# Attention of layer 1: weights split and a context tile loaded during layer 0's mixture, and a new order of the tile pipeline

### Which function is being tuned?

```python
# x: 32 x 32 x 512 (1,024 rows), ctx: 32 x 257 x 512
x = x + L0_xattn(layernorm(x), ctx, ctx, mask, ...)
x = x + L0_attn(layernorm(x), ...)
x = x + L0_ffn(layernorm(x), ...)            # mixture of 8 experts, top 2
x = x + L1_xattn(layernorm(x), ctx, ctx)     # the change acts from here ...
x = x + L1_attn(layernorm(x), Wq, Wk, Wv, Wo)
x = x + L1_ffn(layernorm(x), ...)            # ... to the router of this mixture

def L1_xattn(qm, km, vm):                    # linear in the context, softmax over the features
    qkm = einsum('bqd,bkd->bqk', qm, km) / sqrt(512)
    return softmax(einsum('bqk,bkd->bqd', qkm, vm), axis=-1)

def L1_attn(x, Wq, Wk, Wv, Wo):              # 2 query heads of 128, one key and value head, causal
    k, v = rope(x @ Wk.T), x @ Wv.T
    q = rope(einsum('btd,hkd->bhtk', x, Wq))
    w = softmax(causal(q @ k.T * 128 ** -0.5))
    return concat_heads(w @ v) @ Wo.T
```

### Which lines change?

- The input object of layer 1 now holds the split weights `wqkvh` and `wqkvl`. The raw weights are loaded into the ring buffer through which layer 0's mixture streams its experts, once the last piece of it is split, and DVE splits them behind the mixture's last split.
- The same ring buffer is the first context tile's buffer: its batches 2 and 3 are loaded behind the transposed context, batches 0 and 1 after the split has read the raw weights. The layer's own queue no longer starts with that tile.
- ACT makes the high part of `wo` in period -1. The low part stays on POOL.
- Per period, the sums and the transposed heads of tile j-2 stand ahead of the projections of tile j-1 and of the context product of tile j, and the output projection ahead of the logits. On DVE, `heads(j-2)` stands ahead of the mixture's norm and the rotation; `norm0(j+2)` goes from before the rotation to between `feature_max(j)` and `feature_softmax(j)`.
- The copy of `v` goes from DVE to ACT. `XT0` takes bank 7, and the tail is ordered anew.

```diff
+            if inputs:
+                sp.wait_ge(split, PIECES * E)
+                inputs.load(sp)
...
+            if inputs:
+                inputs.split_weights(dve)
...
+        self.wqkvh, self.wqkvl = sb("wqkvh", [P, K, 4 * HS], F32R), sb("wqkvl", [P, K, 4 * HS], F32R)
+        self.stage = sb("stage", [P, NB, 2, D])
+        self.raw = self.stage[:, 0:2].rearrange("p a b n -> p (a b n)")
...
+        for b in (2, 3):
+            self.load_ctxn0(sp, b)
+        sp.wait_ge(self.weights_split, 1)
+        for b in (0, 1):
+            self.load_ctxn0(sp, b)
+
+    def split_weights(self, dve):
+        high, low = (w[:].rearrange("p k n -> p (k n)") for w in (self.wqkvh, self.wqkvl))
+        dve.wait_ge(self.raw_in, 16)
+        dve.tensor_copy(high, self.raw)
+        dve.drain()
+        dve.tensor_tensor(low, self.raw, high.bitcast(F32), ALU.subtract).then_inc(self.weights_split, 1)
...
-        ORDER = (("LS", 0), ("XT1", 1), ("PTT", 2), ("XT0", -1), ("LT", 0), ("QKV", 1), ("ROWST", 3), ("PV", 2), ("LO", 0),
-                 ("OT", 2), ("RT", 1), ("LG", 3), ("WO", 2), ("SC", 1))
+        ORDER = (("LS", 0), ("XT0", -1), ("XT1", 1), ("PTT", 2), ("LT", 0), ("PV", 2), ("QKV", 1), ("ROWST", 3), ("OT", 2),
+                 ("LO", 0), ("RT", 1), ("WO", 2), ("LG", 3), ("SC", 1))
...
-            load_ctxn(0)
             load_ctxn(1)
...
# POOL, period 0
-                    for i, (low, raw, high) in enumerate(((wqkvl, wqkv, wqkvh), (wol, wo, woh))):
-                        pool.wait_ge(w_high, i + 2)
-                        pool.tensor_tensor(low[:], raw[:], high[:].bitcast(F32), ALU.subtract).then_inc(w_low, 1)
+                    pool.wait_ge(w_high, 2)
+                    pool.tensor_tensor(wol[:], wo[:], woh[:].bitcast(F32), ALU.subtract).then_inc(w_low, 1)
...
# DVE, a period
                 if is_tile(j - 1):
                     low_x(j - 1)
+                if is_tile(j - 2):
+                    heads(j - 2)
                 if is_tile(j - 3):
                     variance(2, j - 3)
                     normed(2, j - 3, core.rows[:, j - 3, :])
+                if is_tile(j - 1):
+                    rotate(j - 1)
+                if is_tile(j - 2):
+                    low_o(j - 2)
+                if is_tile(j):
+                    feature_max(j)
                 if is_tile(j + 2):
                     norm0(j + 2)
-                if is_tile(j - 1):
-                    rotate(j - 1)
-                if is_tile(j - 2):
-                    heads(j - 2)
-                if is_tile(j):
-                    feature_max(j)
-                if is_tile(j - 2):
-                    low_o(j - 2)
                 if is_tile(j):
                     feature_softmax(j)
...
# ACT
-                if j == 0:
-                    act.activation(flat(wqkvh[:]), flat(wqkv[:]), ACT.Copy).then_inc(w_high, 1)
                     act.activation(flat(woh[:]), flat(wo[:]), ACT.Copy).then_inc(w_high, 1)
...
# PE, a period: scores(j), x_T(0, j+1), x_T(1, j-1), exps_T(j-2), scores_T(j), sums(j-2), qkv(j-1), rows_T(j-3),
#               heads_T(j-2), linear(j), rotated_T(j-1), out(j-2), logits(j-3), head_scores(j-1)
```

More of the change, by code:

```diff
@@ L1162, in _, with phase_mixture @@
             logits(T - 1)
-def phase_mixture(nc, core, n, F, biased, eps, scale, prefetch=None, out=None):
+def phase_mixture(nc, core, n, F, biased, eps, scale, inputs=None, out=None):
     A, tab, probs, x = core.A, core.tab, core.probs, core.x
@@ L1206, in phase_mixture @@
         w2h, w2l = sb("w2h", [P, NF, D], F32R), sb("w2l", [P, NF, D], F32R)
-        stage = sb("stage", [P, RING, HALF, 512])
+        stage = inputs.stage if inputs else sb("stage", [P, RING, HALF, 512])
         xh, xl = sb("xh", [P, K, P], F32R), sb("xl", [P, K, P], F32R)
@@ L1312, in _ @@
                 loads(e, False)
-            if prefetch:
-                prefetch(sp)
+            if inputs:
+                sp.wait_ge(split, PIECES * E)
+                inputs.load(sp)
             sp.wait_ge(y_added, 16 * (ST - 1))
@@ L1681, in __init__ @@
     def __init__(self, nc, ctx, A):
-        sb = lambda name, shape: ctx.enter_context(nc.sbuf_tensor("l1_" + name, shape, F32))
+        sb = lambda name, shape, dt=F32: ctx.enter_context(nc.sbuf_tensor("l1_" + name, shape, dt))
         sem = semaphores(nc, ctx, "l1in_")
         self.A = A
-        self.wqkv, self.wo, self.rw = sb("wqkv", [P, K, 4 * HS]), sb("wo", [P, 2, D]), sb("rw", [P, K, E])
+        self.wqkvh, self.wqkvl = sb("wqkvh", [P, K, 4 * HS], F32R), sb("wqkvl", [P, K, 4 * HS], F32R)
+        self.wo, self.rw = sb("wo", [P, 2, D]), sb("rw", [P, K, E])
         self.ctxl = sb("ctxl", [3 * B, D])
         self.ctxT = sb("ctxT", [P, 2, NB, K, SKP])
-        self.weights_in = sem("weights_in")
+        self.stage = sb("stage", [P, NB, 2, D])
+        self.raw = self.stage[:, 0:2].rearrange("p a b n -> p (a b n)")
+        self.raw_in, self.weights_split = sem("raw_in"), sem("weights_split")
+        self.weights_in, self.ctxn0_in = sem("weights_in"), sem("ctxn0_in")
         self.ctxT_in = [[sem(f"ctxT_in{e}{b}") for b in range(NB)] for e in range(2)]
@@ L1694, in load_ctxT, with load_ctxn0 @@
                      .rearrange("a p n -> p (a n)").rearrange("p (k n) -> p k n", k=K)).then_inc(self.ctxT_in[e][b], 16)
+    def load_ctxn0(self, sp, b):
+        sp.dma_start(self.stage[:, b], self.A["ctx"][b:b + 1, 0:2 * P, :].rearrange("a (k p) d -> p (a k) d", p=P))\
+          .then_inc(self.ctxn0_in, 16)
     def load(self, sp):
-        for t, a in ((self.wqkv, "wqkv1"), (self.wo, "wo1"), (self.rw, "rw1")):
+        sp.dma_start(self.raw.rearrange("p (k n) -> p k n", k=K), self.A["wqkv1"].rearrange("(k p) n -> p k n", p=P))\
+          .then_inc(self.raw_in, 16)
+        for t, a in ((self.wo, "wo1"), (self.rw, "rw1")):
             sp.dma_start(t[:], self.A[a].rearrange("(k p) n -> p k n", p=P)).then_inc(self.weights_in, 16)
@@ L1719, in phase_layer1 @@
         flat = lambda a: a.rearrange("p k n -> p (k n)")
-        wqkv, wo, rw, ctxl = inputs.wqkv, inputs.wo, inputs.rw, inputs.ctxl
+        wqkvh, wqkvl, wo, rw, ctxl = inputs.wqkvh, inputs.wqkvl, inputs.wo, inputs.rw, inputs.ctxl
         third = sb("ctxT2", [P, NB, K, SKP])
         ctxT = [inputs.ctxT[:, 0], inputs.ctxT[:, 1], third[:]]
-        ctxn = [sb(f"ctxn{n}", [P, NB, 2, D]) for n in range(FAR_N)]
+        ctxn = [inputs.stage] + [sb(f"ctxn{n}", [P, NB, 2, D]) for n in range(1, FAR_N)]
         mhalf = sb("mhalf", [P, 1])
         stats, mv, veps, rstd = ([sb(f"{a}{n}", [P, w]) for n in range(3)] for a, w in (("stats", 6), ("mv", 2), ("veps", 1), ("rstd", 1)))
-        wqkvh, wqkvl, woh, wol = (sb(n, shape, F32R) for n, shape in (("wqkvh", [P, K, 4 * HS]), ("wqkvl", [P, K, 4 * HS]),
-                                                                     ("woh", [P, 2, D]), ("wol", [P, 2, D])))
+        woh, wol = sb("woh", [P, 2, D], F32R), sb("wol", [P, 2, D], F32R)
         xn, xT0 = [sb(f"xn{n}", [P, D]) for n in range(2)], sb("xT0", [P, K, P])
@@ L1746, in phase_layer1 @@
         weights_in = inputs.weights_in
-        WEIGHTS = 16 * 6
-        ctxT_in, ctxn_in = [sem(f"ctxT_in{t}") for t in range(T)], [sem(f"ctxn_in{t}") for t in range(T)]
+        WEIGHTS = 16 * 5
+        ctxT_in, ctxn_in = [sem(f"ctxT_in{t}") for t in range(T)], [inputs.ctxn0_in] + [sem(f"ctxn_in{t}") for t in range(1, T)]
         mhalf_set, rows_stored = sem("mhalf_set"), sem("rows_stored")
@@ L1755, in phase_layer1 @@
         w_high, w_low, xh_ready, oh_ready, last_split = (sem(a) for a in ("w_high", "w_low", "xh_ready", "oh_ready", "last_split"))
-        BANK = {"LS": 0, "XT1": 1, "PTT": 2, "LT": 3, "XT0": 4, "QKV": 6, "PV": 2, "LO": 7, "OT": 1,
-                "RT": 3, "SC": 4, "WO": 6}
-        ORDER = (("LS", 0), ("XT1", 1), ("PTT", 2), ("XT0", -1), ("LT", 0), ("QKV", 1), ("ROWST", 3), ("PV", 2), ("LO", 0),
-                 ("OT", 2), ("RT", 1), ("LG", 3), ("WO", 2), ("SC", 1))
+        BANK = {"LS": 0, "XT0": 7, "XT1": 1, "PTT": 2, "LT": 3, "PV": 2, "QKV": 6, "OT": 1, "LO": 7,
+                "RT": 3, "WO": 6, "SC": 4}
+        ORDER = (("LS", 0), ("XT0", -1), ("XT1", 1), ("PTT", 2), ("LT", 0), ("PV", 2), ("QKV", 1), ("ROWST", 3), ("OT", 2),
+                 ("LO", 0), ("RT", 1), ("WO", 2), ("LG", 3), ("SC", 1))
         EARLY = 3
-        TAIL = (("XT1", 7), ("PTT", 6), ("ROWST", 3), ("QKV", 7), ("PV", 6), ("LG", 3), ("RT", 7), ("OT", 6), ("ROWST", 4),
-                ("SC", 7), ("WO", 6), ("LG", 4), ("PTT", 7), ("ROWST", 5), ("PV", 7), ("LG", 5), ("OT", 7), ("WO", 7),
-                ("ROWST", 6), ("LG", 6), ("ROWST", 7), ("LG", 7))
+        TAIL = (("XT1", 7), ("PTT", 6), ("ROWST", 3), ("PV", 6), ("QKV", 7), ("OT", 6), ("LG", 3), ("RT", 7), ("WO", 6),
+                ("ROWST", 4), ("SC", 7), ("LG", 4), ("ROWST", 5), ("PTT", 7), ("LG", 5), ("PV", 7), ("ROWST", 6), ("OT", 7),
+                ("LG", 6), ("WO", 7), ("ROWST", 7), ("LG", 7))
         PERIODS = range(-1, T)
```

(72 more changed lines are left out.)

### What does the profiler show before the change?

One profiled execution on the slowest core, in us unless ns is written; L12 is line 12 of the kernel. 1 busy time (PEld: TensorE's weight loads), 2 busy tenths in 40 slices (PEclk: granted clock), 3 DMA queues, 4 the chain that ended last, 5 costly groups with the idle time before them and its releaser, 6 DMA issues. The chain is left out here.

```text
span 1856.3 us, 39153 instructions
## 1 busy us (share of the span) xinstructions
PE 1724.9 (93%) x15100; PEld 1359.1 (73%) x15101; DVE 969.1 (52%) x1588; ACT 642.1 (35%) x1343; POOL 519.0 (28%) x401
## 2 busy tenths in 40 slices
PE   6999999999987999779999986885999999999998
PEld 5777777777755788558888764564888888888886
DVE  2444444344445777457547515777263874748801
ACT  2333333333333111134555433332333333333332
POOL 1111111111102110025655532101443443333432
PEclk9999999999997999779999998996999999999999
DMA  7301111111003000056556729606343663645513
GB/s 255 98 24 46 45 45 34 45 34 34 23 1 129 9 15 15 21 199 181 160 150 190 250 76 399 247 24 210 97 136 105 198 194 100 193 125 187 175 23 102
DMA packets 115867, 213.24 MB, mean 115 GB/s; under 512 B 9128, under 2 KB 30248, under 8 KB 115776
## 3 DMA queue, kind: packets, MB, share of 16 engines
q1 hardware_dynamic: 105760, 188.34, 29.7%
q0 software_dynamic: 10016, 23.60, 6.2%
HBM read 189.03 MB, written 22.87 MB: 114 GB/s over the span
## 5 line engine op out<-in xcount | busy, mean ns | idle before, releaser
L1514 POOL TENSOR_TENSOR x_hl<-rows,x_hh 128x512 fp32r<-128x512 f32 x138 | 192.2, 1393 | 262.8 <-ACT x_hh L1556 261.8
L1653 PE MATMUL x_YP<-x_w2l,x_hh 128*128 128x512 f32 x552 | 228.7, 414 | 1.4 <-DVE x_w2l L1444 0.6
L1623 PE MATMUL x_HP<-x_w1l,x_xh 128*128 128x512 f32 x552 | 222.9, 404 | 1.6 <-ACT x_xh L1531 0.8
L1624 PE MATMUL x_HP<-x_w1h,x_xh 128*128 128x512 f32 x552 | 218.3, 395 | 0.0
L1654 PE MATMUL x_YP<-x_w2h,x_hh 128*128 128x512 f32 x552 | 216.8, 393 | 0.0
L1442 DVE CAST x_w1h<-x_stage 128x1024 fp32r<-128x1024 f32 x88 | 99.7, 1133 | 223.8 <-PE x_HP L1628 221.6
L1541 ACT ACTIVATE rows<-x_HP 128x512 f32<-128x512 f32 x138 | 82.7, 600 | 373.3 <-PE x_HP L1628 372.5
L298 POOL TENSOR_TENSOR c_ctxl<-c_raw,c_ctxh 128x1024 fp32r<-128x1024 f32 x30 | 71.2, 2375 | 387.1 <-ACT c_ctxh L454 387.1
L1628 PE MATMUL x_HP<-x_w1h,x_xl 128*128 128x512 f32 x552 | 149.5, 393 | 0.0
L1657 PE MATMUL x_YP<-x_w2h,x_hl 128*128 128x512 f32 x552 | 148.5, 391 | 0.0
L476 ACT ACTIVATE c_sm<-c_sm,c_nmax 128x257 f32<-128x257 f32 x128 | 64.1, 503 | 208.9 <-DVE c_nmax L405 208.9
(11 more groups left out here) (393 smaller groups left out, 3298.2 us busy)
## 6 DMA issues: line engine op xcount, KB each, us to landing
x_stage<-in_w SPq DMA_DIRECT2D x192, 512.0 KB, 4.0
l_ctxT<-in_ctxT SPq DMA_DIRECT2D x32, 516.0 KB, 11.2
c_raw<-in_ctxT SPq DMA_DIRECT2D x32, 512.0 KB, 3.8
l_ctxn<-in_ctx SPq DMA_DIRECT2D x32, 512.0 KB, 7.5
c_maskt<-in_mask SPq DMA_DIRECT2D x8, 514.0 KB, 4.4
rows_out<-rows SPq DMA_DIRECT2D x16, 256.0 KB, 2.0
sums<-x SPq DMA_DIRECT2D x2, 2048.0 KB, 12.5
x<-sums SPq DMA_DIRECT2D x16, 256.0 KB, 4.5
```

The costliest lines, as they stand in the source:

```text
L1514: pool.tensor_tensor(hl[:, 4 * c:4 * c + 4, :].rearrange("p k n -> p (k n)"), g[c % 2], hh[:, 4 * c:4 * c + 4, :].rearrange("p k n -> p (k ...
L1623: pe.matmul(HP[:, c % 2, :], xh[:, k, :], w1l[:, k, cols], start=(k == 0), stop=False)
L1624: pe.matmul(HP[:, c % 2, :], xh[:, k, :], w1h[:, k, cols], start=False, stop=False)
L1653: pe.matmul(YP[:, 0, :], hh[:, k, :], w2l[:, k, :], start=(k == 0), stop=False)
```

### What were the times without the change?

| what | value |
|---|---|
| time, median of 3 runs | 1858.52 us (1856.36 to 1867.75) |
| profiled execution | 1858.11 us, span 1856.3 us |
| PE busy | 1724.9 us, 93% of the span |
| DVE / ACT / POOL busy | 52% / 35% / 28% |
| layer 1's attention: first PE work to last | 1113.81 to 1260.7 us |
| stretch 1120 to 1140 us | PE busy 8.18 of 20 us, granted clock 0.74, 400 GB/s |
| stretch 1140 to 1160 us | PE busy 17.36 us, DVE busy 14.10 us, granted clock 1.00 |
| stretch 1220 to 1240 us | PE busy 16.85 us, DVE busy 15.40 us, 14 GB/s |

### Faster or slower?

The kernel needs nearly the same time, 0.46% more.

| | before | after |
|---|---|---|
| time, median of 13 runs each | 1861.15 us (1856.36 to 1867.75) | 1870.23 us (1867.71 to 1873.45) |
| ratio | 1 | 1.0046, 95% interval 1.0036 to 1.0055 |
| profiled execution, span | 1856.3 us | 1868.4 us |
| layer 1's attention, from its first POOL instruction to the maximum of the router's logits | 1111.2 to 1261.0: 149.8 us | 1113.3 to 1273.2: 159.9 us |
| PE busy, granted clock in that stretch | 118.33 us, 0.88 | 128.21 us, 0.85 |

The change made the kernel 0.46% slower. Of the 12.1 us between the two spans, 10.1 us lie in layer 1's attention. The rest stood ahead of it: layer 0's mixture began at 786.7 us before and at 790.0 us after, and took 324.5 and 323.3 us.

The account below looks back on a forecast made before the run. PE runs layer 1's attention (147 of 1856 us) but waits for DVE at its start and at late norms; 5.6 us gained, some 2 us lost, small returns: 3 to 8 us faster, 1853 us, range 1846 to 1860.

Parts of the forecast that it names:

- The start: Layer 1's attention start: without POOL's 4.56 us weight split, PE goes on at about 1130.8 instead of 1136.4 us, 5.6 us gained.
- The loads in the mixture: Layer 0's mixture: the earlier loads of weights and first context tile hide there; no separate time was given.
- the price of the norm in the periods: Periods after the start: about 1.8 us more in each of 1 and 2, 1.4 less in 3, nothing net in 4 to 7.
- The remark that fewer stops may keep the clock up: PE in layer 1's attention: fewer stops may keep its clock up; no size was given.
- The tail: End of layer 1's attention, after the last period: its time stays within 1 us.
- The prediction's strongest way to the other side: Six periods with the norm: its 2.46 us lands whole on each, 14.8 us against 5.6 and 1.8 gained, about 1866 us.

### Why was the prediction wrong?

The forecast was 1853 us, 3 to 8 us faster, reckoned from a median of 1858.52 us; the kernel became 9.1 us slower (1861.15 to 1870.23). TensorE, VectorE and GpSimd are PE, DVE and POOL in the profile; period j is the one in which tile j has its context scores.

**The main cause.** The change puts the first norm of tile j+2 on DVE between the maximum and the softmax of tile j's features. That is the leg from the context product to the normed rows that TensorE transposes next, so TensorE stands still for 1.2 to 2.6 us in each of periods 2 to 6, and most of these periods' projections then run at half clock or begin at it. With this one call put back ahead of the rotation, the changed kernel took 1858.96 instead of 1870.23 us; moved alone, in a kernel that has only the early loads, it took the time from 1853.11 to 1863.02 us. About 10 to 11 us, more than the whole loss, hang on the place of that norm. How they are made up differs: with the call put back in the changed kernel, 9.0 of the 12.4 us by which the layer got shorter in the profile were TensorE's busy time (128.21 to 119.24), the same matmuls running faster; with the call moved alone, waits were the larger part (4.4 of 7.5 us).

**The start was right.** The prediction counted 5.6 us gained at the layer's start, because POOL's split of 4.56 us no longer holds up the root of tile 2's norm. TensorE began the transposes of tile 0's normed rows 5.7 us earlier in the layer. With the early loads alone, in the old order, it was 7.6 us at that point and 8.9 us at the end (1853.11 against 1862.02 us), since the norm ends there before the feature maximum can start.

**The loads in the mixture were right.** They were said to hide there. The mixture took 324.5 us before and 323.3 us after.

**The step that failed: the price of the norm in the periods.** The prediction saw the leg and said 1.8 us more in each of periods 1 and 2, 1.4 us less in period 3, and nothing net in periods 4 to 7, some 2 us in all. The changed kernel lost 11.2 us between the context scores of tile 2 and the transposes of tile 7's normed rows. Of these, 4.9 us are time in which TensorE stood still (10.6 us before, 15.5 after), so the waits were counted too low; periods 6 and 7, said to lose nothing, wait 2.4 us more for normed rows (the 1.14 us of period 7 stand in a leg without the moved norm, and stayed at 1.13 us when the norm was put back). The other 6.3 us are the same work at a lower clock (busy 78.03 us before, 84.28 after), and for that the prediction had no term at all. In the period behind the scores of tile 2 TensorE stood still for 2.58 us and came back with short transposes; the granted clock fell from 1.00 to 0.50 at about 1149 us and returned at 1156 us, so that that period's projections took about 630 ns a matmul instead of about 390. That period grew from 12.7 to 17.8 us. In the kernel before, the wait of 1.76 us for the heads stood ahead of the output projection, which has six matmuls of 128x512 to be slowed; the new wait stands ahead of the projections, which have twelve. Waits of that size did not always bring the clock down: with the norm moved alone, three of four waits of 2.0 to 2.5 us left the projections behind them at about 400 ns a matmul. What decides it stays open.

That the clock is a part of its own is shown by a run that left the norm where the change put it: with eight matmuls whose result is thrown away put on TensorE ahead of each wait, in place of standing still, the changed kernel took 1862.13 us, 8.1 us less. The layer's mean granted clock rose from 0.85 to 0.93, and the projections' median fell from 628 to 399 ns. The Trainium skill, page "TensorE: Matmul & The Clock Gate", section "HAM oscillation — how this bites in real kernels", describes a kernel in which a wait for DMA at every tile makes each tile start at half clock. The trace agrees in part, for waits on VectorE: of the seven projections after tile 0's, those of tiles 1, 4, 5 and 7 ran mostly at about 630 ns a matmul. Those of tiles 3 and 6 ran at about 400 ns behind waits of 1.20 and 1.14 us, and those of tile 2 did so from the third matmul on, behind 2.03 us.

**The remark that fewer stops may keep the clock up failed with it.** Six waits for normed rows and five for the heads became ten for normed rows, so there were hardly fewer stops, and the layer's clock was 0.85 against 0.88.

**The tail was mis-sized.** It was said to stay within 1 us, and it grew from 25.3 to 29.9 us (tile 7's transposes to the last maximum). With the lists of the tail put back alone, the kernel took 1867.09 us, 3.1 us less. The changed tail lets the logits of tile 6 go ahead of tile 7's output projection, 1.85 us at half clock, on the chain that ends last. Another 1.2 us are not the tail's own order: tile 7's projections took 4.2 instead of 3.0 us, at half clock behind a wait of 3.02 us.

**What it comes to.** From 1861.15 us: 8.9 us gained by the early loads, 11.3 us lost by the norm, 1.4 to 3.1 us by the tail, and about 4 us by the rest of the order (the kernel with the norm and the tail both put back took 1857.56 us, against 1853.11 with the early loads alone). That makes a loss of 8 to 10 us. The terms come from separate runs, so their sum is no proof. Which of the remaining moves costs these 4 us was not tried one by one, but the traces show where they lie. With the heads put ahead of the projections, that kernel keeps up to tile 7's context scores (0.7 us ahead of the kernel with the early loads alone) and loses 5.4 us behind them: the waits for the normed rows of tiles 6 and 7 are 1.14 and 3.01 us instead of 0.29 and 2.16, and the projections behind them, most of their first eight matmuls at half clock, take 4.2 and 4.4 us instead of 3.0 and 3.1.

The prediction's strongest way to the other side, the norm's 2.46 us whole in six periods and 1866 us, named the right call and nearly the right time (1870.23 us), but as a longer wait. The measured waits were shorter, and the half clock behind them and the tail made up the difference, so that the near hit was luck.

### What carries over to other kernels?

Price a wait of TensorE together with what runs behind it: here 1.2 us cost nothing more where the matmuls behind it still ran at the full clock, and 1.3 us more where most of the next twelve large ones ran at half clock (4.4 against 3.1 us). Moving a call of a serial engine out of one leg puts it into another, so look for the leg during which TensorE has work of its own; here the norm had stood beside the projections. When a change joins a preparation with a new order, time the preparation alone.

### What did the runs show of the hardware?

The clock's fall came late and stayed long: TensorE stood still for 2.58 us and came back at 1148.60 us, the clock fell at about 1149.3 us (the slice from 1149 to 1150 has 0.65), and it stayed at half until about 1156.1 us (0.94 in the slice from 1156), through busy work. Equal waits did not always bring it down: 1.20 us ahead of tile 3's projections left them at 400 ns, 1.21 us ahead of tile 4's came before most of them at 630 ns, and with the norm moved alone a wait of 2.46 us ahead of tile 2's left them at 400 ns. Eight matmuls whose result is thrown away, before each wait, were worth 8.1 us to this kernel, the top of the 4 to 8 us that had been expected.
